# Layer normalisations, attention, similarity, experts and involution in two shared blocks, with waits for tiles in place of the barriers between them

### What does this kernel compute?

```python
x = x + _L0_conv_ref(_ln_c(x), ...)              # linear attention, 8 heads
t = t + _L0_ffn_ref(_ln_t(t), ...)               # 8 experts, hidden 256
x = x + _L1_conv_ref(_ln_c(x), ...)              # relu(cosine similarity) ** 2
t = t + _L1_ffn_ref(_ln_t(t), ...)               # 8 experts, hidden 128
x = x + _L2_conv_ref(_ln_c(x), ...)              # Mamba-2 scan, gate, projection
t = t + _L2_ffn_ref(_ln_t(t), ...)               # 8 experts, hidden 256
x = x + _L3_conv_ref(_ln_c(x), ...)              # involution, doubled
t = t + _L3_ffn_ref(_ln_t(t), ...)               # 8 experts on a normalised, scaled input

def _involution(x, w_reduce, w_span, gamma, beta):
    r = jnp.einsum('bchw,oc->bohw', x, w_reduce)
    mean, var = ...                              # over batch and pixels
    r = relu((r - mean) * rsqrt(var + 1e-5) * gamma + beta)
    kern = jnp.einsum('bchw,kc->bkhw', r, w_span)          # 9 taps a pixel
    return jnp.einsum('bckhw,bkhw->bchw', patches(x), kern)
```

### What was edited?

All stages up to `mamba_project` share one block, and all from `mamba_gate` to the end another; `mamba_scan` keeps its own. Inside a shared block the engines run on from one stage into the next. In place of the barriers stand waits:

- ahead of a stage that follows a `layer_norm`, PE waits until all eight tiles are scaled (they use all banks); SP's copies of XN wait only for the tiles that they read;
- a `layer_norm` gets `until`, which lets it centre a tile as soon as the stage before has finished that tile (`after_experts`, `after_similarity`, `after_gate`), and take the first mean when the banks are free. For that it lays its temporary tiles out at the end of ARENA;
- the involution's front joins the block of its loop: Identity by tile as each product ends, sums for the eight tiles together, Relu by pair, so that `kern` of pair 0 can start after the first of four; the inverse root by 14 steps on DVE without ACT; the padded images load during it. Both parts of `fold_shift` and `fold_gain` move there from the end of the scan;
- the preparation of tile 0 for the L3 router is spread over the last two pairs.

Cut to its core:

```diff
+        def within(block):
+            return nc.Block() if block is None else nullcontext(block)
...
-        def layer_norm(dst, src, eps, affine=None, gain=1.0, arriving=False):
+        def layer_norm(block, dst, src, eps, affine=None, gain=1.0, arriving=False, until=None):
...
+            a.used = ARENA_N - (NT // 2 + 3 * VB + SB) * T
...
                     def center(t):
+                        if until:
+                            until(pe, "center", t)
...
# similarity, sync
+                        sp.wait_ge(ln_scaled.sem, ln_scaled.at((q + 1) * 2 - NT))
                         sp.dma_start(XS[:, q % 2, :], XN[:, q * S:(q + 1) * S]).then_inc(s_input[q % 2].sem, 16)
# similarity, tensor
+                    pe.wait_ge(ln_scaled.sem, ln_scaled.at(0))
                     norm(0)
...
-        def fold_shift(pe):
-            for b in range(E * HIDDEN["L3"]):
+        def fold_shift(part):
+            n = E * HIDDEN["L3"] // 2
+            for b in range(part * n, (part + 1) * n):
...
# involution, tensor
+                pe.wait_ge(ln_scaled.sem, ln_scaled.at(0))
+                for t in range(NT):
+                    mm(PS[:, t, :], w("i_wr"), XN[:, t * T:(t + 1) * T], start=True, stop=True)\
+                        .then_inc(b_reduced.sem, 1)
+                pe.wait_ge(b_total.sem, b_total.at(NT))
+                mm(PS[:, 6, 0:NT], w("pairs"), TOTAL, start=True, stop=True).then_inc(b_moment.sem, 1)
+                fold_shift(0)
+                pe.wait_ge(b_total.sem, b_total.at(NT + 1))
+                mm(PS[:, 7, 0:1], w("pairs"), SS, start=True, stop=True).then_inc(b_moment.sem, 1)
+                fold_shift(1)
+                pe.wait_ge(b_total.sem, b_total.at(NT + 2))
+                pe.wait_ge(f_done.sem, f_done.at(1))
# involution, scalar
+                for t in range(NT):
+                    act.wait_ge(b_reduced.sem, b_reduced.at(t + 1))
+                    f(RR[:, t * T:(t + 1) * T], PS[:, t, :], ACT.Identity, accum_out=TOTAL[:, t:t + 1])\
+                        .then_inc(b_total.sem, 1)
+                act.wait_ge(b_chain.sem, b_chain.at(1))
+                f(RN, RR, ACT.Square, bias=NEGM, accum_out=SS).then_inc(b_total.sem, 1)
+                act.wait_ge(b_chain.sem, b_chain.at(MOMENTS))
+                for q in range(Q):
+                    f(RN[:, q * S:(q + 1) * S], RR[:, q * S:(q + 1) * S], ACT.Relu, bias=SHIFT, scale=SCALE)\
+                        .then_inc(b_total.sem, 1)
...
-                                ((1, "center", 0), (4, "invert", 0), (10, "rank", 0), (11, "center", 1),
-                                 (13, "weigh", 0), (15, "invert", 1)) if k else ())
+                                ((3, "weigh", 0), (5, "center", 1), (8, "invert", 1)) if k else
+                                ((2, "center", 0), (7, "invert", 0), (17, "rank", 0)))
...
+        def after_experts(pe, step, t):
+            if step == "center":
+                if t == 0:
+                    pe.wait_ge(e_gelu.sem, e_gelu.at(0))
+                pe.wait_ge(e_fold.sem, e_fold.at(t + 1 - NT))
+            elif t == 0:
+                pe.wait_ge(e_scaled.sem, e_scaled.at(0))
+        def after_gate(pe, step, t):
+            if step == "center":
+                if t == 0:
+                    pe.wait_ge(o_root.sem, o_root.at((Q - 1) * 2))
+                pe.wait_ge(o_done.sem, o_done.at(max(t // 2 + 1, Q - 1)))
+            elif t == 0:
+                pe.wait_ge(o_root.sem, o_root.at(Q * 2))
+                pe.wait_ge(o_done.sem, o_done.at(Q))
```

187 lines of the change are left out of this document (100 added, 87 removed).

### Where does the old version spend its time?

How to read it: one execution, slowest core, us unless ns; L and a number is a source line. 1 busy time by engine, 2 the same in 40 slices (tenths; PEclk the granted TensorE clock), 3 DMA queues, 4 the chain that set the end, 5 groups by cost and what they waited for, 6 DMA issues and landing times. The chain is left out here.

```text
span 1878.8 us, 50402 instructions
## 1 busy us (share of the span) xinstructions
PE 1660.1 (88%) x20792; PEld 759.1 (40%) x20792; DVE 932.2 (50%) x2080; ACT 880.7 (47%) x1185; POOL 519.1 (28%) x692
## 2 busy tenths in 40 slices
PE   7988999988998899789788887799999577799998
PEld 3553333333333332233677772333333233333332
DVE  3455544334665556430566654644442278645442
ACT  3225555554555355444445436355555500355554
POOL 0001222220000255501466651122323055122223
PEclk8899999998998799899899987899999799899999
DMA  5004232310000575258234312233232031242422
GB/s 246 12 12 90 48 78 59 71 21 34 12 1 23 124 159 124 50 198 294 63 111 140 125 42 90 46 65 73 54 84 46 0 34 11 50 93 52 94 60 63
DMA packets 88049, 143.24 MB, mean 76 GB/s; under 512 B 35256, under 2 KB 53816, under 8 KB 87824
## 3 DMA queue, kind: packets, MB, share of 16 engines
q1 hardware_dynamic: 87952, 142.02, 29.4%
HBM read 106.07 MB, written 25.44 MB: 70 GB/s over the span
## 5 line engine op out<-in xcount | busy, mean ns | idle before, releaser
L1236 ACT ACTIVATE ARENA<-PS,W 128x1024 f32<-128x1024 f32 x384 | 408.6, 1110 | 340.5 <-PE PS L1158 237.8
L1068 POOL TENSOR_TENSOR ARENA<-ARENA 128x512 f32<-128x512 f32 x168 | 213.0, 1268 | 729.8 <-DVE ARENA L1358 729.8
L1158 PE MATMUL PS<-ARENA,W 128*64 128x512 f32 x1536 | 350.8, 598 | 21.9 <-DVE ARENA L1358 21.9
L1135 PE MATMUL PS<-ARENA,W 64*128 64x512 f32 x1536 | 361.3, 609 | 1.9 <-DVE ARENA L1273 1.9
L1358 DVE SCALAR_TENSOR_TENSOR ARENA<-PS,W,ARENA 128x512 f32<-128x512 f32 x192 | 144.1, 750 | 328.4 <-PE PS L1158 314.0
L1158 PEld LDWEIGHTS PS<-ARENA,W 128*64 128x64 f32 x1536 | 101.9, 136 | 261.1 <-issue 218.6
L1135 PEld LDWEIGHTS PS<-ARENA,W 64*128 64x128 f32 x1536 | 141.1, 188 | 163.8 <-issue 109.0
L581 POOL TENSOR_TENSOR ARENA<-ARENA 128x512 f32<-128x512 f32 x56 | 71.0, 1268 | 292.7 <-DVE ARENA L913 291.1
L2338 PE MATMUL PS<-ARENA 32*32 32x32 f32 x8448 | 104.8, 196 | 6.7 <-issue 6.3
L751 ACT ACTIVATE ARENA<-PS,W 128x1024 f32<-128x1024 f32 x64 | 68.0, 1110 | 70.9 <-PE PS L655 70.9
L2338 PEld LDWEIGHTS PS<-ARENA 32*32 32x32 f32 x8448 | 93.7, 105 | 10.7 <-issue 7.3
(11 more groups left out here) (244 smaller groups left out, 2256.3 us busy)
## 6 DMA issues: line engine op xcount, KB each, us to landing
ARENA<-scratch_g SPq DMA_DIRECT2D x64, 768.0 KB, 11.8
ARENA<-scratch_g SPq DMA_DIRECT2D x64, 256.0 KB, 5.9
W<-w_dram SPq DMA_DIRECT2D x1, 7307.5 KB, 24.6
ARENA<-XN SPq DMA_DIRECT2D x12, 512.0 KB, 3.7
ARENA<-XN SPq DMA_DIRECT2D x16, 256.0 KB, 11.2
scratch_x<-ARENA SPq DMA_DIRECT2D x8, 512.0 KB, 3.7
scratch_b<-ARENA SPq DMA_DIRECT2D x8, 512.0 KB, 4.0
scratch_z<-ARENA SPq DMA_DIRECT2D x8, 512.0 KB, 3.9
```

The lines of the kernel that those rows point to most:

```text
L1068: nc.gpsimd.tensor_tensor(SUM[:, k, :], SUM[:, k, :], TMP[:, e % 2, :], ALU.add)\
L1135: last = mm(PS[:, (u % UPS) * R + r, :], w(layer + "_w1", b * 128, (b + 1) * 128, half(r)), XS[half(r), t % 2, :], start=True, stop=True)
L1158: last = mm(PS[half(r), out_of(e), :], w(layer + "_w2", b * C, (b + 1) * C), H[:, u % HS, r * T:(r + 1) * T], start=part == 0, stop=part = ...
L1236: f(H[:, u % HS, :], PS[:, at:at + R, :].rearrange("p a b -> p (a b)"), ACT.Gelu, bias=w(layer + "_b1", b, b + 1)).then_inc(e_gelu.sem, 1)
```

### How long did it take before?

| | us |
|---|---|
| median of 3 runs | 1882.13 |
| lowest, highest | 1871.58, 1884.21 |
| profiled execution: time | 1880.6 |
| profiled execution: span of its trace | 1878.8 |
| PE busy (share of the span) | 1660.1 (88%) |
| DVE, ACT, POOL busy | 932.2, 880.7, 519.1 |
| mean granted clock of PE | 0.94 of 2.4 GHz |

### What was predicted before the run?

PE, busy 88% of the span, was taken as the bound, with long waits where stages end; gains read gap by gap sum to 50.5 us, taking the profiled 1880.6 to 1830.1, forecast 1831 (1814 to 1847).

### What happened to the run time?

New time over old: 0.974, so faster.

| | before | after |
|---|---|---|
| median, us | 1879.56 (4 runs) | 1831.46 (4 runs) |
| lowest to highest | 1871.58 to 1884.21 | 1822.85 to 1835.05 |
| profiled execution: time, span | 1880.6, 1878.8 | 1835.05, 1832.8 |
| mean granted clock of PE | 0.938 | 0.948 |

The ratio is 0.974 with a 95% interval of [0.9706, 0.9773]: 2.6% faster, 48 us by the medians and 46.0 between the spans of the two profiles. The forecast was 1831 (1814 to 1847).

A forecast was written before the change was run, and what follows sets the result against it.

The forecast's parts named there:

- Boundaries: Normalisations behind both deep_experts (9.8 together), the L1 experts (5.8) and the gate (5.8), and entry to the L1 experts (4.2): us gained.
- 1.7 behind the similarity: Normalisation behind the similarity: PE had waited 1.72 us and now follows only its own last product; 1.7 us gained.
- Rival 2: Joined normalisations: PE's clock falls to 1.2 GHz or PE stalls, about 2.7 us at each of four; 1844 us, 13%.
- Normalisation into the similarity: Start of the similarity: PE starts 2.5 instead of 6.5 us after its last product; 4.0 us gained.
- Attention's start: Ahead of the attention: the first XN copy lands behind the weights' load, PE starts at 29.1 not 31.46; 2.3 us gained.
- End of the scan: Scan's last work: with the fold gone the block ends with SP's store; 4.8 us gained.
- Front: Involution, up to its first multiplications: shorter Identity and Relu, no barrier and load before kern; 8.5 us gained, bounds 6 and 9.5.
- Prepared tile: Involution's loop: moved router steps fill two DVE pauses of 1.23 us for POOL; 3.0 us gained, bounds 0 and 3.5.
- Affine boundaries: Ahead of mamba_project and the projection: only the barrier goes, POOL's last addition still releases PE; 0.6 us for both.
- Rival 1: Attention: a pause of 1.7 in place of 4.02 us no longer drops PE's clock, 13.3 us more gained; 1818 us, 23%.
- Rival 3: All stage starts: first waits come when the barrier did, so only 17 us are gained; 1863 us, 5%.
- Rival 4: Experts starting straight behind a normalisation stay at 1.2 GHz, outweighing the gain; slower, 1915 us if 140 us are affected; 4%.

### Why was the prediction right?

- **Boundaries (9.8, 5.8, 5.8, 4.2).** Right, each within 0.2. (The 1.7 behind the similarity was right too: PE's last product there is followed by the first centring one without a pause, and the other 1.4 of the 3.11 go with the similarity's own clock: its length times the share of 2.4 GHz not granted was 8.9 before and 7.5 after.) The yardstick of one undisturbed normalisation, moved to the moment when PE's first inputs are there, was the whole method. Rival 2's stall did not come: 0.97 to 1.00.
- **Normalisation into the similarity (4.0, measured 2.6).** The term left ACT's table load out. It was in the kernel before, hidden by the barrier and the copy; the question "what else of ACT stands between the last Exp and the Square" would have found it.
- **Attention's start (2.3, measured 0.4).** I took PE to start 0.9 behind a load that ends at 28.2. The copy did land 1.2 behind the load and PE started 0.1 behind it, but the load ended at 29.7. The Trainium skill ("DMA: Bandwidth & Descriptors", section "Queues, rings and completion order") has the copies on a ring consumed in order, and the trace agrees: the first packets of the XN copy start at 27.72, 27.77 and 27.78, at the moments when the first of the load's last packets end. What I left out is that the copy disturbs the load's tail. The median of the load's last sixteen packets was 2.7 to 3.1 in each of the ten profiles with a copy queued behind it (2.8 in the first), and 2.2, the median of its other packets too, in the four with none behind it; the slowest ended at 29.3 in place of 27.8. The load landed at 29.3 to 30.5 in those ten, and at 28.2 and 28.9 in the two where the copies were issued only after 27. In five of the later profiles the copy landed beyond 31, which the prediction had named as a sign of being wrong. The lower bound, 0, was the better value, as the run with late copies says: 11 us of earlier issue were worth nothing.
- **End of the scan (4.8, measured 4.9)**, and 4.1 with the fold put back.
- **Front (8.5, measured 7.3).** The 8.8 holds a 1.0 taken off for which the prediction gives no reason: its terms are 2.8 + 2.8 + 4.2 = 9.8. Up to the first multiplication 9.9 were gained, but not by these terms alone. The `i_wr` products with the pause ahead of them took 1.5 less, by the clock (8.8 in place of 10.0 for the products), and from the last step of the moments to the first multiplication it took 3.9 (9.6 before), where the terms have 2.6: PE's `kern` at 1.2 GHz ended last, not `fold_gain`. That `kern` would also pace the next four I named, priced at 1.5 and took for the less likely case; it cost 2.6. How much the clock has in this term the other profiles show: from the last tile to the fifth multiplication the changed kernel and its variants took 25.2 to 28.7, against 34.6 in the one profile of before, 5.9 to 9.5 less.
- **Prepared tile (3.0, measured 1.4).** The mechanism, two filled pauses of 1.2, is there; the bound that I named and set aside, DVE waiting behind the router's products on PE, takes most of it back. The prediction had named these waits as a sign of being wrong.
- **Affine boundaries (0.6, measured -0.05).** The second gave its 0.3. At the first the barrier went, but POOL's last addition took 0.65 longer beside DVE's first instruction of the next stage; the term had left out what would run there.
- **Sum.** The terms gave 50.5; with 1.7 for the similarity's and 1.4 for the preparation they measure 43.5. What no edit accounts for is the rest, 2.5: attention 3.2, L1 experts -3.6, similarity 1.4, loop 1.4, all others 0.1. These partly cancel in this pair of profiles. The upper bounds that the prediction names add up to some 54, not 57. That the median fell on the forecast is partly luck: the terms came out 7.0 smaller than forecast, 2.5 came from stretches without a term, and the medians differ by 2 more than the spans. The attention alone varies by more than most terms.
- **Rival 1** is what the attention did in the run with late copies, and in both kernels whose pause was taken away by an earlier copy; with the change's own pause it never did (85.9 to 94.8). Rival 3 is refuted by the waits. Rival 4 is refuted by the time: the L0, L2 and L3 experts had a clock of 0.99 to 1.00 before and after. But what the prediction held against it was misread: the L1 experts had the low clock for their first 21 us in the trace of before already (the stretch below), and again after the change.

```profile
606.40:627.30 20.90, 15.71 (x52) 9.85 (x52) 7.14 (x23) 5.08 (x7) 0.00 (x0) 0.50 0.22 65
```

### What carries over to other kernels?

A barrier costs little itself; it costs what stands behind it that need not. Read each one as a gap with two ends, take an undisturbed run of the stage behind it as the yardstick, and place it at the moment when its first inputs are ready; that sized the four boundaries behind the experts and the gate within 0.2 us. When barriers go, look at what they hid: a table load that was free, another engine's next stage that now runs beside the last work of this one, a copy that queues behind a bulk load and slows its end. And compare stretches between marks, not medians, where the terms are smaller than what the clock does from run to run.

### What did the runs show of the hardware?

- The granted clock of unchanged code is not a property of the code. The attention took 77.0 to 94.8 in the fourteen profiles. A low state lasted there although PE was busy without a break (22.0 of 22.0 in the first pair). The Trainium skill ("TensorE: Matmul & The Clock Gate", section "Part 1: The HAM clock gate") holds that sustained activity releases it; the attention's first pair, whose products use half of PE's rows in part, was such activity and did not release it here, while in three profiles it kept the full clock once it had it. The similarity took from 152 us at a mean clock of 0.95 to 157 at 0.92 in the changed kernel and those variants that keep its waits.
- Two pauses of 3.1 ahead of the same normalisation code had different outcomes, 19.0 and 17.3 us.
- A small store (the gates of the first L1 tile) landed after 1.8 in eleven profiles and after 3.0 to 3.5 in three.
- Copies that were queued behind a load of 7.3 MB started as its last packets ended and stretched these packets from 2.2 to some 3; the load itself landed at 29.3 to 30.5 in place of 28.2 and 28.9.
- A table load costs its 1.28 for a set that is already there.
- POOL's addition of 1.56 took 2.21 beside a DVE product of two inputs from SBUF. DVE's additions of two such inputs took from 0.69, alone, to 1.68, with POOL at work for 1.13 of it; that POOL is the cause there no run tests.
